# The last layer's prelude: rotating bank pairs for the first row maxima, another order of the units

### Which function is being tuned?

```python
tokens = x.reshape(B, C, N).transpose(0, 2, 1)                 # C = 256, N = 1024
qkv = (tokens @ w_proj + b_proj).reshape(B, N, 8, 3 * 32)
q, k, v = jnp.split(qkv, 3, axis=-1)
attn = jax.nn.softmax(jnp.einsum('bihd,bjhd->bijh', q, k) * 32 ** -0.5, axis=2)
res = jnp.einsum('bijh,bjhd->bihd', attn, v).reshape(B, N, 256)
out = res @ w_out + b_out + tokens
```

### What was edited?

The units come in another order, k and q of the second chunk right behind the first two, and use banks 0 and 1 in turn for all but the last two. The first maxima go to pairs of banks that rotate, and TensorE waits for one reduction less before it starts a query tile's four matmuls. In `convolve3` the waits for the high and low parts of the input are made per channel tile, and a unit can be made in two parts. The first maxima stand at other places between the products of the third layer and the units, and three units (before: one) come behind `turn_max3(0)`. Some waits of the later stages name single units in place of all. Number and shape of the matmuls and of the reductions are the same.

```diff
@@ -233,19 +233,24 @@
 
 
 
-        UNITS = [("q", 0, 0), ("k", 0, 0), ("v", 0, 0), ("v", 0, 1), ("k", 0, 1), ("q", 0, 1),
-                 ("q", 1, 0), ("k", 1, 0), ("v", 0, 2), ("v", 0, 3), ("k", 1, 1), ("q", 1, 1)]
-        UNIT_BANKS = (0, 1, 6, 7)
+        UNITS = [("q", 0, 0), ("k", 0, 0), ("k", 0, 1), ("q", 0, 1), ("v", 0, 0), ("v", 0, 1),
+                 ("v", 0, 2), ("v", 0, 3), ("k", 1, 0), ("q", 1, 0), ("k", 1, 1), ("q", 1, 1)]
+        UNIT_BANKS = (0, 1, 0, 1, 0, 1, 0, 1, 0, 1, 7, 4)
         BESIDE = 2
 
-        LATE = 1
-        FIRST_BANK = 2
-
-        START3 = [("unit", 2), ("unit", 3), ("unit", 4), ("unit", 5), ("first", 0), ("unit", 6), ("first", 1), ("unit", 7), ("first", 2),
-                  ("unit", 8), ("first", 3), ("unit", 9), ("unit", 10)]
+        LATE = 3
+        FIRST_BANKS = (2, 4, 0, 2, 4, 0, 2, 4, 6, 2, 4, 6, 2, 4, 6, 2)
 
         def unit_bank(n):
-            return banks[:, UNIT_BANKS[n % len(UNIT_BANKS)], :]
+            return banks[:, UNIT_BANKS[n], :]
+
+        def unit_before(n):
+
+            return max((k for k in range(n) if UNIT_BANKS[k] == UNIT_BANKS[n]), default=None)
+
+        def first_pair(half, t, at):
+
+            return FIRST_BANKS[NCH * (half * TCH + t) + at // 2]
 
         def qk_before(n):
 
@@ -292,8 +297,11 @@
         four_from = RING.index(("score", WIDE_FROM, 0))
         RING_BANK = [n % RING3 if n < four_from else (MAX_BANK, 0, 1, 2)[(n - four_from) % 4] for n in range(len(RING))]
 
+        def max_bank_number(c):
+            return MAX_BANK + c % MAX_BANKS
+
         def max_bank(c):
-            return banks[:, MAX_BANK + c % MAX_BANKS, :]
+            return banks[:, max_bank_number(c), :]
 
         def row_bank(n):
 
@@ -599,37 +607,49 @@
             attend(2)
 
 
-            def convolve3(n):
+            def convolve3(n, tiles=range(CT)):
 
                 kind, g, at = UNITS[n]
                 dst = unit_bank(n)
-                pe.wait_ge(lo_done[3], CT * ((at if kind != "v" else at // 2) + 1))
-                if n == 0:
-                    pe.wait_ge(w3_lo, 3)
-                if BESIDE <= n < 2 * BESIDE:
-                    pe.wait_ge(x_new[2], CT + 1 + n - BESIDE)
-                if n >= 4:
-                    if UNITS[n - 4][0] == "v":
-                        pe.wait_ge(unit_hi, n - 3)
-                    else:
-                        pe.wait_ge(unit_full, qk_before(n - 3))
+                ch = at if kind != "v" else at // 2
+                if tiles[0] == 0:
+                    if n == 0:
+                        pe.wait_ge(w3_lo, 3)
+                    if n == BESIDE:
+                        pe.wait_ge(first_done, NCH * (TCH - 1))
+                    before = unit_before(n)
+                    if before is not None:
+                        if UNITS[before][0] == "v":
+                            pe.wait_ge(unit_hi, before + 1)
+                        else:
+                            pe.wait_ge(unit_full, qk_before(before + 1))
                 if kind == "v":
+                    pe.wait_ge(lo_done[3], CT * (ch + 1))
                     for e in range(2):
                         for t in range(CT):
                             ins = mm3(dst[:, e * C:(e + 1) * C], halves(h_both, full, t, tile(2 * at + e)), halves(w_qkv3, full, 2, t), t == 0, t == CT - 1)
                 else:
-                    for t in range(CT):
-                        ins = mm3(dst, halves(w_qkv3, full, "qk".index(kind), t, tile(g)), halves(h_both, full, t, chunk(at)), t == 0, t == CT - 1)
-                ins.then_inc(unit_made, 1)
+                    w_both = halves(w_qkv3, full, "qk".index(kind))
+                    for t in tiles:
+                        pe.wait_ge(hi_done[3], CT * ch + t + 1)
+                        for i in range(2):
+                            mm(dst, w_both[i][:, t, tile(g)], h_hi[:, t, chunk(at)], start=t == 0 and i == 0, stop=False)
+                        pe.wait_ge(lo_done[3], CT * ch + t + 1)
+                        ins = mm(dst, w_both[0][:, t, tile(g)], h_lo[:, t, chunk(at)], start=False, stop=t == CT - 1)
+                if tiles[-1] == CT - 1:
+                    ins.then_inc(unit_made, 1)
 
             def first_maxima(half, t):
 
                 pe.wait_ge(unit_hi, 1 + unit_index("k", 0, half))
-                if half or t:
-                    pe.wait_ge(first_done, NCH * (half * TCH + t))
+                group = half * TCH + t
+                if group:
+                    pe.wait_ge(first_done, NCH * group - 1)
+                if group == 1:
+                    pe.wait_ge(unit_full, BESIDE)
                 for hd in range(HG):
                     rows = slice(D * hd, D * (hd + 1))
-                    ins = mm(banks[:, FIRST_BANK + hd, :], qk3[0][0][0][rows, tile(t)], qk3[0][1][0][rows, chunk(half)], start=True, stop=True)
+                    ins = mm(banks[:, first_pair(half, t, hd) + hd % 2, :], qk3[0][0][0][rows, tile(t)], qk3[0][1][0][rows, chunk(half)], start=True, stop=True)
                     if hd % 2:
                         ins.then_inc(first_made, 1)
 
@@ -645,8 +665,8 @@
                         pe.wait_ge(*stack_of("k", g, key_chunk))
                 if c == 0:
                     pe.wait_ge(first_done, 2 * NCH * TCH)
-                    pe.wait_ge(unit_hi, len(UNITS))
-                    pe.wait_ge(unit_full, qk_before(len(UNITS)))
+                if max_bank_number(c) == UNIT_BANKS[len(UNITS) - 2] and c < MAX_BANKS:
+                    pe.wait_ge(unit_full, qk_before(len(UNITS) - 1))
                 if c >= MAX_BANKS:
                     pe.wait_ge(max3_done, c - MAX_BANKS + 1)
                 mm(max_bank(c), stacks[g][0][0:ST, ch, hd, tile(t)], stacks[g][1][0:ST, half, hd, :], start=True, stop=True).then_inc(max3_made, 1)
@@ -663,8 +683,7 @@
                 g, ch, jt = n // NCH, n % NCH, s % NT
                 if jt == 0 and hd == 0:
                     if n == 0:
-                        pe.wait_ge(unit_full, qk_before(len(UNITS)))
-                        pe.wait_ge(unit_hi, len(UNITS))
+                        pe.wait_ge(unit_full, qk_before(len(UNITS) - 2))
                         pe.wait_ge(first_done, 2 * NCH * TCH)
                         pe.wait_ge(*stack_of("q", 0, 0))
                         for key_chunk in range(NCH):
@@ -702,6 +721,8 @@
 
                 n, at = k // (NT // 2), k % (NT // 2)
                 pe.wait_ge(sum3_done, k + 1)
+                if k == 0:
+                    pe.wait_ge(unit_full, qk_before(len(UNITS)))
                 if at == 0 and n:
                     pe.wait_ge(inverted, (DIVIDE_PARTS - 1) * (n - 1) + 1)
                 ins = add_denominators(2 * k, at == 0, at == NT // 2 - 1)
@@ -722,19 +743,23 @@
             weigh(2, 1, 0, range(NT // 2))
             for n in range(BESIDE):
                 convolve3(n)
-            weigh(2, 1, 0, range(NT // 2, NT))
+            weigh(2, 1, 0, range(NT // 2, 6))
             first_maxima(0, 0)
+            weigh(2, 1, 0, range(6, NT))
+            first_maxima(0, 1)
             weigh(2, 1, 1, range(3))
-            first_maxima(0, 1)
-            weigh(2, 1, 1, range(3, 6))
             first_maxima(0, 2)
-            weigh(2, 1, 1, range(6, NT))
+            weigh(2, 1, 1, range(3, NT))
             first_maxima(0, 3)
-            for what, n in START3:
-                if what == "unit":
-                    convolve3(n)
-                else:
-                    first_maxima(1, n)
+            convolve3(2)
+            convolve3(3, range(1))
+            first_maxima(1, 0)
+            convolve3(3, range(1, CT))
+            for t in range(1, TCH):
+                convolve3(3 + t)
+                first_maxima(1, t)
+            for n in range(3 + TCH, len(UNITS) - LATE):
+                convolve3(n)
             turn_max3(0)
             for n in range(len(UNITS) - LATE, len(UNITS)):
                 convolve3(n)
@@ -1229,7 +1254,8 @@
                 of_heads = half_max[:, 0, :, half].rearrange("p (h t) -> p h t", h=HG)
                 for at in range(0, HG, 2):
                     dve.wait_ge(first_made, NCH * (half * TCH + t) + at // 2 + 1)
-                    nc.vector.tensor_reduce(of_heads[:, at:at + 2, t], banks[:, FIRST_BANK + at:FIRST_BANK + at + 2, :], AX_X, ALU.max).then_inc(first_done, 1)
+                    first = first_pair(half, t, at)
+                    nc.vector.tensor_reduce(of_heads[:, at:at + 2, t], banks[:, first:first + 2, :], AX_X, ALU.max).then_inc(first_done, 1)
 
             def invert_denominators(n, part):
```

### Where does the old version spend its time?

One profiled execution on the slowest core, in us unless ns is written; L12 is line 12 of the kernel. 1 busy time (PEld: TensorE's weight loads), 2 busy tenths in 40 slices (PEclk: granted clock), 3 DMA queues, 4 the chain that ended last, 5 costly groups with the idle time before them and its releaser, 6 DMA issues.

```text
span 361.8 us, 4756 instructions; the slowest of 8 cores (354.5 to 361.8 us)
## 1 busy us (share of the span) xinstructions
PE 340.7 (94%) x1853; PEld 236.9 (65%) x1853; DVE 218.5 (60%) x354; ACT 167.6 (46%) x301; POOL 157.1 (43%) x92
## 2 busy tenths in 40 slices
PE   8699999999999999999799988779999999999993
PEld 6488887888888878878599756634445454433431
DVE  2465679644856895546966286678877777701014
ACT  1052465320534662424864215455456566678720
POOL 1020555400005564002892515465556775789920
PEclk9699999999899999999999999999999999999999
DMA  6660000000000000000000044558100000000011
GB/s 133 207 192 0 1 2 0 3 0 0 2 0 0 2 1 3 0 0 2 0 2 0 15 103 96 137 132 198 24 2 0 2 1 0 2 1 3 0 60 58
DMA packets 6439, 12.49 MB, mean 35 GB/s; under 512 B 1584, under 2 KB 1776, under 8 KB 6416
## 3 DMA queue, kind: packets, MB, share of 16 engines
q1 hardware_dynamic: 5936, 11.64, 12.3%
q0 software_dynamic: 192, 0.39, 0.5%
q10 hardware_dynamic: 288, 0.15, 0.3%
HBM read 4.80 MB, written 1.05 MB: 16 GB/s over the span
## 4 chain that ended last, share of the span: by engine, by line
PE 76%; DVE 17%; DMA 3%; ACT 2%; issue 1%; SPq 0%; ACTq 0%; DVEq 0%
PE banks L374 32%; PE banks L680 9%; PE banks L691 9%; PE banks L652 5%; PE banks L507 5%; PE banks L698 4%; DVE half_max L1232 4%; DVE half_max L1220 4%; DMA xa<-in_x 3%; PE banks L454 3%; DVE full_max L1125 2%; PE banks L718 2%; DVE row_max L1123 2%; DVE turned L1131 1%; PE banks L632 1%
## 5 line engine op out<-in xcount | busy, mean ns | idle before, releaser
L1220 DVE TENSOR_REDUCE half_max<-banks 128x1 f32<-128x512 f32 x96 | 59.4, 681 | 19.8 <-PE banks L652 19.8
L374 PE MATMUL banks<-turned,v_hi 128*128 128x512 f32 (+1 forms) x224 | 62.4, 365 | 0.0
L959 POOL TENSOR_TENSOR rden<-den,neg_one 128x1 f32<-128x1 f32 x24 | 13.0, 542 | 84.2 <-ACT probs L817 84.1
L680 PE MATMUL banks<-turned 97*128 97x512 f32 x128 | 48.4, 422 | 0.3 <-ACT h L917 0.3
L961 POOL TENSOR_TENSOR probs<-probs,rden 128x1024 f32<-128x1024 f32 x24 | 45.5, 1896 | 1.9
L374 PEld LDWEIGHTS banks<-turned,v_hi 128*128 128x128 f32 x224 | 39.2, 189 | 6.4 <-issue 0.7
L652 PE MATMUL banks<-turned 96*128 96x512 f32 x96 | 39.7, 418 | 2.6 <-ACT probs3b L896 1.4
L680 PEld LDWEIGHTS banks<-turned 97*128 97x128 f32 x128 | 23.2, 188 | 27.9 <-issue 11.7
L374 PE MATMUL banks<-turned,v_lo 128*128 128x512 f32 (+1 forms) x112 | 40.2, 359 | 0.0
L817 ACT ACTIVATE probs<-banks,bias 128x1024 f32<-128x1024 f32 x24 | 26.8, 1117 | 28.0 <-DVE bias L1126 25.2
L1131 DVE TENSOR_TENSOR turned<-banks,turned 128x512 fp32r<-128x512 f32 x48 | 30.8, 684 | 13.1 <-ACT turned L823 13.1
(11 more groups left out here) (167 smaller groups left out, 646.3 us busy)
## 6 DMA issues: line engine op xcount, KB each, us to landing
raw<-in_w SPq DMA_DIRECT2D x4, 512.0 KB, 9.3
turned<-u_lo SPq DMA_DIRECT2D x24, 64.0 KB, 2.0
turned<-v_lo SPq DMA_DIRECT2D x12, 128.0 KB, 2.3
turned<-v_hi SPq DMA_DIRECT2D x12, 128.0 KB, 2.3
turned<-u_hi SPq DMA_DIRECT2D x18, 64.0 KB, 2.0
xa<-in_x SPq DMA_DIRECT2D x2, 512.0 KB, 7.7
out<-xa SPq DMA_DIRECT2D x4, 256.0 KB, 2.5
raw<-in_w SPq DMA_DIRECT2D x1, 768.0 KB, 10.7
```

Source lines behind the costliest of these rows:

```text
L374: ins = mm(dst, lhs[i], rhs[j], start=first and n == 0, stop=last and n == 2)
L680: mm(dst, stacks[g][1][0:ST + 1, jt // TCH, hd, tile(jt % TCH)], stacks[g][0][0:ST + 1, ch, hd, :], start=True, stop=True).then_inc(ring3_ ...
L1220: nc.vector.tensor_reduce(half_max[:, n % 2, m // NCH, m % NCH:m % NCH + 1], max_bank(c), AX_X, ALU.max).then_inc(max3_done, 1)
```

### How long did it take before?

| what | before |
|---|---|
| median of the timed runs | 364.26 us |
| the profiled execution's own time | 363.59 us |
| its span (slowest core; the 8 cores: 354.5 to 361.8) | 361.8 us |
| PE busy (x instructions) | 340.7 us, 94% (x1853) |
| DVE busy | 218.5 us, 60% |
| ACT busy | 167.6 us, 46% |
| POOL busy | 157.1 us, 43% |
| PE busy in 206 to 221, 221 to 234, 234 to 237 us | 13.49 of 15, 10.18 of 13, 1.61 of 3 us |
| PE busy in 246 to 262 and 262 to 342 us | 15.71 of 16, 79.61 of 80 us |
| granted TensorE clock in all of these stretches | 1.00 |
| copies into the stacks on the SyncE queue, 64 KB each | median 2.0 us from issue to landing |

### What did the forecast say?

The prediction took the 42 stack copies on the SyncE queue to bound the next maxima's start: 237.06 less 234.3 gives 2.8 us, and 364.26 less 2.8 gives 361.5 us, with a range from 359.8 to 363.6.

### What happened to the run time?

Faster: a run takes 0.58% less time than it did.

The kernel after takes 362.44 us (median of 9 runs, 361.1 to 363.32) against 364.26 (median of the 9 runs beside them). The ratio is 0.9942, 95% interval 0.9915 to 0.9969: 2.1 us faster (1.1 to 3.1). Two of the 9 runs before, of 390.67 and 404.57 us, were in a slower state of the chip, and the ratio leaves them out. The profiled execution took 363.24 us, with a span of 361.2 on its slowest core.

The account below looks back on a forecast made before the run.

Parts of the forecast that it names:

- VectorE would run without gaps: First maxima: with rotating bank pairs and an earlier first tile, VectorE's reductions end near 227.5 us instead of 233.1.
- TensorE would be ready for the next maxima: Behind the reductions: 0.5 us for join and transpose, then three units of 1.4 to 1.6, put TensorE there at about 232.5.
- the copies into the stacks would cap this: Next maxima need 42 SyncE-queue copies, ending at 232.3; maxima start near 234.3 instead of 237.06, a gain of 2.8 us.
- the queue waited for the low part of k of the second chunk: SyncE queue: twenty-four copies took 16.53 us, 1.4 more than twice the 7.57 of twelve; this wait goes.
- the 2.0 us to landing: Stack copies: about 2.0 us to land after the copies end at 232.3, so the maxima start near 234.3.
- the steps behind merely start earlier: Behind the next maxima's start: the steps keep TensorE full and only start earlier.
- The way to the other side: VectorE held by third-layer additions and split, reductions still ending near 233; three units put maxima at about 238, kernel 365.2 us.
- 1.7 us of waiting: VectorE's list during the first maxima: 1.7 us of waiting for two additions and a split, which themselves take about 2.2.

### Why was the prediction right, and where its sum was off?

The main cause of the measured 2.1 us (ratio 0.9942): TensorE and VectorE no longer take turns over the first row maxima, so the join of those maxima comes 6.0 us earlier (27.34 to 21.32 us behind the first copy into a stack, mean of the cores). With the rotation of the bank pairs undone alone it came 4.1 us later, with the v units put back ahead of k and q of the second chunk 2.1 us later, so the two make up the 6.0. Only 2.0 of it arrive, as the next stage then waits for the SyncE queue's copies, and loses TensorE's clock behind that wait on most cores.

- **That VectorE would run without gaps, and end its reductions near 227.5 us in place of 233.1:** right; it ended at 227.25, and its idle time fell from 11.9 to 5.3 us. The 11.9 was not all for turns, as the prediction read it: 6.6 us were the wait for the first tile (5.2 after), 2.6 the wait for k of the second chunk, and 2.7 the turns, four of 0.68. With the rotation of banks undone alone a wait of 0.68 us came back at five of the eight query tiles, the join was 4.1 us later, and the kernel took 0.9999 of the time before (0.9969 to 1.0029). By the trace this rotation is worth 1.0 of the 2.0 us, which that interval allows. The other microsecond belongs to what that run kept, and was not taken apart by a run of its own; the trace gives 0.7 of it to an earlier start of the next maxima, as TensorE no longer waits 1.45 us for ScalarE's copies of the last unit, and 0.3 to the stretch behind.
- **That TensorE would be ready for the next maxima near 232.5 us of the span, 4.5 earlier:** right. On the slowest core it was ready at 232.31 (the maxima's start, 235.27, less its idle wait, 2.96).
- **That the copies into the stacks would cap this, and the gain be 2.8 us:** the cap is shown. With three copies moved to GpSimd's queue the changed kernel took 0.9869 of the time before, and its maxima began 2.1 us earlier; the same edit in the kernel before gave 1.0023. The Trainium skill, "DMA: Bandwidth & Descriptors", section "Rules for kernel authors", says that spreading DMAs over issuing engines saves only the issue time; the trace agrees: three issues fewer, at 0.63 us from start to start, brought the last needed one forward by 2.0 us.
- **The term that was mis-sized: "the queue waited for the low part of k of the second chunk", 1.4 us that would go.** I subtracted two times 7.57 from 16.53 and gave all of the rest to one wait. On the slowest core that wait was 0.5 us (0.8 on average), and the other 1.0 was a copy whose issue took 1.54 in place of 0.59 us, beside a load of instructions. That one stayed (1.66 us after), so the copies ended hardly earlier: the last was issued at 27.23 us where it had been at 27.36, on average at 26.72 for 27.25. The maxima began 2.0 us earlier on that core, 2.5 on average, where 2.8 was forecast. It came this near by luck in part, as a second slip pulled the other way: the sum put the 2.0 us to landing behind the end of the last issue, and the trace counts them from its start (issued at 233.20, landed 2.03 us later), 0.6 us earlier.
- **The term that was missing: the clock.** The prediction had the steps behind merely start earlier. TensorE's wait for the copies grew from 1.45 to 2.44 us, its granted clock fell to 0.50 around its end or behind it on six of eight cores (two before), on the slowest for some 6 us, and the stretch to the first product with v grew by 0.5 us on average, 1.1 on the slowest core. The two cores with the shortest waits, 1.68 and 1.78 us, kept 1.00 and took 8.9 us.
- **The way to the other side, reductions that still end near 233 and three units behind them, 365.2 us:** did not come. VectorE's additions and split of the third layer cost it 1.7 us of waiting, as the sum had.
- **Not in the prediction: that the order of the units brings nothing.** With the v units put back ahead of k and q of the second chunk the kernel took 0.993 of the time before, about the same as with the whole change (0.9942). Its join was 2.1 us later, and TensorE did not wait for the copies. It waited 3.0 us for the join ahead of the transpose instead, its clock fell to 0.50 for some 3 us behind that on all eight cores, and its last three units ended about 1.4 us later by it.

That it is the idle wait which drops the clock is likely, not settled. With the v units first, where TensorE waited 3.0 us in another place, the clock fell there, on all eight cores, and not behind the copies. With three copies fewer on the queue the wait was 0.37 us on average and no core lost the clock; with the rotation undone no wait in this stretch was over 1.2 us, and no core lost it either. But with ten short matmuls in the gap three cores still did, after idling 0.67 and 1.40 us and, for half as long a fall, 0.61, while others that idled 0.70 and 1.36 did not. And the wait of 1.45 us in the kernel before was the same on all cores, and two of eight lost the clock.

### What carries over to other kernels?

When two engines that take turns are set free of each other, list everything else that the next stage waits for, with its own earliest time, and take the latest: here a chain of 42 small copies at 0.63 us each hid 2 us behind the engines, and moving three of them gave more than the change itself. An idle gap of TensorE ahead of a dense stage can cost more than its length. Another order of the work moved the gap and the fall of the clock with it (v units first: 3.0 us ahead of the transpose); what took the fall away, and most of the gap, was to shorten what TensorE waited for, here the chain of copies. And when a group of equal instructions takes longer than count times duration, look at the longest of them before giving the rest to one wait.

### What did the runs show of the hardware?

- An issue of a copy on the SyncE queue takes 0.59 us, but beside each 16 KB load of instructions on queue q8 in this stretch, in all eight traces and on every core, one took 0.8 to 2.2 us; twenty more TensorE instructions (ten matmuls with their weight loads) moved such a load from about 31 to 23 us behind the first copy, and with it the long issue.
- TensorE's granted clock fell to 0.50 around the end of a wait of 2.4 to 3.0 us or behind it on all fourteen cores that had one in this stretch (six of the kernel after, eight with the v units first), and behind the 1.45 us of the kernel before on two of eight, with three heads on GpSimd's queue there on one of eight. Elsewhere, waits of 0.6 to 1.8 us went either way. A full fall made 9.6 to 10.0 us of the stretch of 8.9 us behind it.
